# A gated scan with a quantized GEMM: another order of the engines' work in the first twelve steps

### What is the reference?

```python
x  = L0_attn_x                                   # 4 x 2048 x 512, f32
xn = (x - mean(x)) / sqrt(var(x) + 1e-5)         # over the 512 features
# gated recurrence, over the 2048 tokens of each of the 4 sequences
z  = sigmoid(xn @ Wz.T + bz)
h_tilde = xn @ Wh.T + bh
log_a = log(1.0 - z + 1e-08);  b = z * h_tilde
h  = scan of h_t = exp(log_a_t) * h_{t-1} + b_t, from 0
# quantized GEMM
x_q = (bf16(xn) / s_in).astype(float8_e4m3fn)
k_q = (kernel / s_k).astype(float8_e4m3fn)       # 512 x 512
y  = bf16((x_q @ k_q) * (s_in * s_k)) + bias
out = x + h + y
```

### Which lines change?

The arithmetic is the same; what changes is where in each engine's program the work of the first steps stands.

- TensorE: 3 idle transposes stand behind the turn of tile 0 and 3 behind the small transposes, in place of 6 behind the turn of tile 1. The turns of tiles 1, 2 and 3 and of W block 1 get other places. A first quarter (`first_half`: two tiles of the first step, for z or for h) waits for the low part of W only between its first four and its next four matmuls.
- GpSimd: tiles 2 and 3 get their scales one by one and not as a pair; tile 5 goes behind the gate of step 0; one more tile (9) is normalised ahead of the loop. In the loop a block's cast comes one step later in the order, ahead of the tiles of that step.
- VectorE: another order up to step 2, with one more tile measured ahead of the loop, and from there on each tile measured one step earlier. The rounding of the quantized kernel is at steps 3, 4, 6 and 7 in place of 4, 5, 6 and 7.
- ScalarE: scaling and splitting of W block 1 stand earlier; the quantized kernel's first block is scaled ahead of the loop; the casts of xn to fp8 and back run over steps 4 to 12 in place of 4 to 7.
- The DMA turn of group 1 for the GEMM is issued at step 10 in place of 8, and the second load of x for group 1 at step 11 in place of 10.

```diff
--- before.py
+++ after.py
@@ -26,7 +26,6 @@
 E4M3_LEAST = 2.0 ** -6
 E4M3_ROUND = 1.5 * 2.0 ** 20
 E4M3_OVER = 7.33e35
-WARM_UP = 6
 SAFE_S_IN_SQUARED = 2.0 ** -6
 
 
@@ -59,12 +58,12 @@
     BACK_STEP = {k: s for s in range(STEPS) for k in backs(s)}
 
 
-    FIRST_STATS = {3: (9, 10)}
-    FIRST_LOW = {3: (8,), 4: (9, 10)}
-    FIRST_ROUND = {4: (0, 1), 5: (2, 3), 6: (4, 5), 7: (6, 7, 8)}
+    FIRST_STATS = {3: (10,), 4: (11, 12)}
+    FIRST_LOW = {3: (8, 9), 4: (10,)}
+    FIRST_ROUND = {3: (), 4: (0, 1), 5: (2, 3), 6: (4,), 7: (5,), 8: (6, 7), 9: (8,), 10: (9, 10), 11: (11,), 12: (12, 13)}
 
     def stats_at(s):
-        return FIRST_STATS[s] if s in FIRST_STATS else range(s + 7, min(s + 8, TILES))
+        return FIRST_STATS[s] if s in FIRST_STATS else range(s + 8, min(s + 9, TILES))
 
     def low_at(s):
         return FIRST_LOW[s] if s in FIRST_LOW else range(s + 6, min(s + 7, TILES))
@@ -78,12 +77,12 @@
 
 
     LAST_BACK = [BACK_STEP[g * EB + EB - 1] for g in range(G)]
-    Q_STEP = [6, 8] + [LAST_BACK[g - 2] + 1 for g in range(2, G)]
+    Q_STEP = [6, 10] + [LAST_BACK[g - 2] + 1 for g in range(2, G)]
     STORE_STEP = [LAST_BACK[g] + 2 for g in range(G - 1)]
-    AGAIN_STEP = [7, 10] + [LAST_BACK[g - 2] + 3 for g in range(2, G - 2)] + [50, 54]
-
-    KERNEL_SCALE = {3: 0, 4: 1, 5: 2, 6: 3}
-    KERNEL_ROUND = {4: 0, 5: 1, 6: 2, 7: 3}
+    AGAIN_STEP = [7, 11] + [LAST_BACK[g - 2] + 3 for g in range(2, G - 2)] + [50, 54]
+
+    KERNEL_SCALE = {3: 1, 5: 2, 6: 3}
+    KERNEL_ROUND = {3: 0, 4: 1, 6: 2, 7: 3}
 
     with ExitStack() as ctx:
         def sb(name, shape, dt):
@@ -432,16 +431,16 @@
                 links[0] += 1
                 ins.then_inc(rstd_chain, 1)
 
-            def scales_of(t, n=1):
+            def scales_of(t):
                 i, j = t % 4, t % SCALE_SLOTS
-                pool.wait_ge(moments_done, t + n)
-                chain(nc.gpsimd.tensor_scalar(var_eps[:, i:i + n], moments[:, i:i + n, 1], XN_SCALE ** -2,
+                pool.wait_ge(moments_done, t + 1)
+                chain(nc.gpsimd.tensor_scalar(var_eps[:, i:i + 1], moments[:, i, 1:2], XN_SCALE ** -2,
                                               EPS * XN_SCALE ** -2, ALU.mult, ALU.add))
-                chain(nc.gpsimd.tensor_scalar(minus_mean[:, j:j + n], moments[:, i:i + n, 0], -1.0, 0.0,
+                chain(nc.gpsimd.tensor_scalar(minus_mean[:, j:j + 1], moments[:, i, 0:1], -1.0, 0.0,
                                               ALU.mult, ALU.add))
                 pool.wait_ge(rstd_chain, links[0])
-                nc.gpsimd.tensor_tensor(rstd[:, j:j + n], var_eps[:, i:i + n], minus_half[:, 0:n], ALU.pow).then_inc(
-                    rstd_ready, n)
+                nc.gpsimd.tensor_tensor(rstd[:, j:j + 1], var_eps[:, i:i + 1], minus_half[:, 0:1], ALU.pow).then_inc(
+                    rstd_ready, 1)
 
             def normalise(t):
                 i, j = t % 4, t % SCALE_SLOTS
@@ -487,29 +486,26 @@
                 scales_of(t)
                 normalise(t)
 
-            tile(0)
-            tile(1)
-            scales_of(2, 2)
-            normalise(2)
-            normalise(3)
-            tile(4)
-            tile(5)
+            for t in range(5):
+                tile(t)
             scale_w(2)
             gate(0)
+            tile(5)
             tile(6)
             scale_w(3)
             gate(1)
             tile(7)
             gate(2)
             tile(8)
+            tile(9)
             for s in range(EB - 1, STEPS):
                 gate(s)
                 for k in backs(s - 1):
                     add_x(k)
+                if s - 1 in KERNEL_ROUND:
+                    cast_kernel(KERNEL_ROUND[s - 1])
                 for t in stats_at(s):
                     tile(t)
-                if s in KERNEL_ROUND:
-                    cast_kernel(KERNEL_ROUND[s])
                 if s == LAST:
                     for k in backs(s)[:-1]:
                         add_x(k)
@@ -554,11 +550,10 @@
                 nc.scalar.activation(x_hi[:, 0, t], first_bank(t),
                                      ACT.Copy).then_inc(x_hi_ready, 1)
 
-            def scale_w(eb):
+            def scale_w(w, eb):
                 act.wait_ge(row_inv_ready, eb)
-                for w in range(2):
-                    nc.scalar.activation(wnat[:, eb, w], wnat[:, eb, w], ACT.Copy,
-                                         scale=row_inv[:, w, eb:eb + 1]).then_inc(w_scaled_by_act, 1)
+                nc.scalar.activation(wnat[:, eb, w], wnat[:, eb, w], ACT.Copy,
+                                     scale=row_inv[:, w, eb:eb + 1]).then_inc(w_scaled_by_act, 1)
 
             def to_bf(t):
                 act.wait_ge(xn_ready, t + 1)
@@ -624,29 +619,31 @@
             sum_rows(1, 1)
             to_bf(0)
             first_high_part(2)
+            scale_w(0, 1)
+            scale_w(1, 1)
+            split_w(0, 1)
             first_high_part(3)
-            scale_w(1)
+            split_w(1, 1)
             sum_rows(0, 2)
             sum_rows(1, 2)
-            split_w(0, 1)
             to_bf(1)
-            split_w(1, 1)
             gate(0)
             high_part(4)
-            to_bf(2)
             sum_rows(0, 3)
             sum_rows(1, 3)
             split_w(0, 2)
+            to_bf(2)
+            high_part(5)
             gate(1)
-            high_part(5)
             split_w(1, 2)
             to_bf(3)
             to_bf(4)
+            split_w(0, 3)
             high_part(6)
-            split_w(0, 3)
-            high_part(7)
             gate(2)
             split_w(1, 3)
+            high_part(7)
+            scale_kernel(0)
             to_bf(5)
             for s in range(EB - 1, STEPS):
                 gate(s)
@@ -849,50 +846,33 @@
             measure(0)
             measure(1)
             scale_first_w(0)
+            measure(2)
             scale_first_w(1)
             row_unscale(0)
             dve.wait_ge(rows_loaded, 3 * 16)
             v.tensor_copy(bias_row[:], bias_row16[:]).then_inc(bias_row_ready, 1)
-            measure(2)
+            first_low_part(0)
+            split_w_lo(0, 0)
+            first_low_part(1)
             measure(3)
-            split_w_lo(0, 0)
-            first_low_part(0)
-            first_low_part(1)
+            split_w_lo(1, 0)
+            scale_rows(1)
             dve.wait_ge(cols_turned, 1)
             v.tensor_copy(cols[:], py[:, 0, 0, 0:3 * EB]).then_inc(cols_ready, 1)
-            split_w_lo(1, 0)
-            scale_rows(1)
+            first_low_part(2)
             measure(4)
-            first_low_part(2)
+            split_w_lo(0, 1)
             first_low_part(3)
+            split_w_lo(1, 1)
             dve.wait_ge(cols_ready, 1)
             dve.wait_ge(setup, count[0])
             scale_bh(0)
+            scale_bh(1)
+            scale_rows(2)
+            gate(0)
             measure(5)
-            scale_rows(2)
-            scale_bh(1)
-            split_w_lo(0, 1)
-            split_w_lo(1, 1)
-            gate(0)
+            scan(0)
             measure(6)
-            scan(0)
-            scale_rows(3)
-            split_w_lo(0, 2)
-            scale_bh(2)
-            low_part(4)
-            measure(7)
-            gate(1)
-            split_w_lo(1, 2)
-            scan(1)
-            low_part(5)
-            split_w_lo(0, 3)
-            scale_bh(3)
-            low_part(6)
-            gate(2)
-            split_w_lo(1, 3)
-            low_part(7)
-            scan(2)
-            measure(8)
             dve.wait_ge(scales_loaded, 2 * 16)
             v.tensor_scalar(s_scaled[:, 0:1], scales[:, 0:1], XN_SCALE, None, ALU.mult)
             v.tensor_tensor(s_square[:], scales[:, 0:1], scales[:, 0:1], ALU.mult)
@@ -900,6 +880,24 @@
             v.reciprocal(s_inverse[:], s_scaled[:])
             v.tensor_tensor(s_product[:], scales[:, 0:1], scales[:, 1:2], ALU.mult).then_inc(scales_ready, 1)
             chain(v.tensor_scalar(is_safe[:], s_square[:], SAFE_S_IN_SQUARED, None, ALU.is_ge))
+            split_w_lo(0, 2)
+            scale_rows(3)
+            split_w_lo(1, 2)
+            scale_bh(2)
+            low_part(4)
+            gate(1)
+            measure(7)
+            scan(1)
+            low_part(5)
+            split_w_lo(0, 3)
+            scale_bh(3)
+            low_part(6)
+            measure(8)
+            gate(2)
+            split_w_lo(1, 3)
+            low_part(7)
+            scan(2)
+            measure(9)
             safe = v.value_load(is_safe[0:1, 0:1], min_val=0, max_val=1)
             for s in range(EB - 1, STEPS):
                 to_measure, to_split = stats_at(s), low_at(s)
@@ -977,11 +975,16 @@
                 last.then_inc(py_done, 1)
 
             def first_half(w, half):
+
                 tiles = HALVES[half]
                 dst = (pz, ph)[w][:, 0, tiles]
+                pe.wait_ge(w_hi_ready, w + 1)
+                pe.wait_ge(x_hi_ready, tiles.stop)
+                for kb in range(KB):
```

(21 more changed lines are left out.)

### What does the profiler show before the change?

How to read it: one execution, slowest core, us unless ns; L and a number is a source line. 1 busy time by engine, 2 the same in 40 slices (tenths; PEclk the granted TensorE clock), 3 DMA queues, 4 the chain that set the end, 5 groups by cost and what they waited for, 6 DMA issues and landing times.

```text
span 420.4 us, 6528 instructions
## 1 busy us (share of the span) xinstructions
PE 399.4 (95%) x1884; PEld 187.5 (45%) x1884; DVE 336.4 (80%) x510; ACT 333.8 (79%) x544; POOL 321.9 (77%) x402
## 2 busy tenths in 40 slices
PE   2999997999999999999999999999999999999991
PEld 2754443444444444444444444444444444444441
DVE  4696798888888888877787778777877778978985
ACT  3685788799888889888878888888888889979560
POOL 5484678899999998887787778788877786876642
PEclk9999999999999999999999999999999999999998
DMA  8955157598999999999989899999999999999744
GB/s 221 282 173 119 59 100 150 151 187 187 184 247 163 202 245 196 223 191 227 193 200 194 184 199 177 220 193 204 194 203 167 218 180 208 196 190 199 148 101 100
DMA packets 174260, 77.54 MB, mean 184 GB/s; under 512 B 98956, under 2 KB 165004, under 8 KB 174220
## 3 DMA queue, kind: packets, MB, share of 16 engines
q1 hardware_dynamic: 173136, 76.56, 90.1%
q10 hardware_dynamic: 1084, 0.53, 0.5%
HBM read 36.18 MB, written 16.78 MB: 126 GB/s over the span
## 4 chain that ended last, share of the span: by engine, by line
PE 77%; POOL 8%; DVE 7%; ACT 2%; issue 2%; DMA 1%; ACTq 1%; POOLq 0%; DVEq 0%
PE py L976 12%; PE pz L964 11%; PE pz L958 11%; PE pz L959 11%; PE ph L958 11%; PE ph L964 11%; PE ph L959 11%; POOL kq L469 2%; DVE w_natural L800 2%; POOL xn L455 1%; DMA bias_row<-in_L_ffn_bias_dram 1%; POOL rstd L443 1%; POOL a L483 1%; DVE x_again L735 1%; DVE stats L688 1%
## 5 line engine op out<-in xcount | busy, mean ns | idle before, releaser
L958 PE MATMUL ph<-x_hi,w_hi 128*128 128x512 f16 (+1 forms) x264 | 97.8, 373 | 4.3 <-DVE b L786 4.3
L959 PE MATMUL pz<-x_hi,w_lo 128*128 128x512 f16 (+1 forms) x260 | 98.1, 378 | 0.0
L958 PE MATMUL pz<-x_hi,w_hi 128*128 128x512 f16 (+1 forms) x260 | 98.1, 378 | 0.0
L959 PE MATMUL ph<-x_hi,w_lo 128*128 128x512 f16 (+1 forms) x264 | 97.7, 373 | 0.0
L476 POOL TENSOR_TENSOR out_sb<-out_sb,x_again 128x512 f32<-128x512 f32 x56 | 91.4, 1635 | 6.6 <-DMA x_again<-in_L_attn_x_dram 2.5
L744 DVE TENSOR_TENSOR n_lo<-xn,n_hi 128x512 f16<-128x512 f32 x60 | 44.8, 746 | 46.4 <-ACT n_hi L550 46.3
L443 POOL TENSOR_TENSOR rstd<-var_eps,minus_half 128x1 f32<-128x1 f32 (+1 forms) x63 | 76.8, 1220 | 5.3 <-POOL minus_mean L440 0.2
L609 ACT ACTIVATE z<-pz,cols,unscale 128x512 f32<-128x512 f32 x64 | 49.3, 770 | 32.0 <-PE pz L964 32.0
L483 POOL TENSOR_SCALAR a<-one_minus_z 128x512 f32<-128x512 f32 x64 | 39.8, 621 | 39.5 <-ACT one_minus_z L614 37.4
L964 PE MATMUL pz<-x_lo,w_hi 128*128 128x512 f16 (+1 forms) x260 | 66.3, 378 | 0.0
L964 PE MATMUL ph<-x_lo,w_hi 128*128 128x512 f16 (+1 forms) x264 | 66.0, 373 | 0.0
(11 more groups left out here) (85 smaller groups left out, 492.3 us busy)
## 6 DMA issues: line engine op xcount, KB each, us to landing
x_ring<-in_L_attn_x_dram SPq DMA_DIRECT2D x14, 1024.0 KB, 6.0
x_again<-in_L_attn_x_dram SPq DMA_DIRECT2D x56, 256.0 KB, 4.8
out_dram<-out_sb SPq DMA_DIRECT2D x56, 256.0 KB, 4.6
x_ring<-in_L_attn_x_dram SPq DMA_DIRECT2D x16, 256.0 KB, 6.5
out_dram<-x_ring SPq DMA_DIRECT2D x4, 256.0 KB, 4.1
out_dram<-out_sb SPq DMA_DIRECT2D x6, 128.0 KB, 2.6
w_natural<-in_L_attn_Wz_dram SPq DMA_DIRECT2D x8, 64.0 KB, 3.8
w_natural<-in_L_attn_Wz_dram SPq DMA_DIRECT2D x4, 128.0 KB, 4.4
```

The source lines that it names most:

```text
L958: pe.matmul(dst, w_hi[:, w, kb, cut], x_hi[:, slot, tiles, kb], start=(kb == 0), stop=False)
L959: pe.matmul(dst, w_lo[:, w, kb, cut], x_hi[:, slot, tiles, kb], start=False, stop=False)
```

### How long did it take before?

| what | value |
|---|---|
| time, median of 3 runs | 421.69 us (421.08 to 422.62) |
| the profiled execution's own time | 422.21 us |
| its span in the trace | 420.4 us |
| TensorE matmul busy | 399.4 us (95%) |
| VectorE busy | 336.4 us (80%) |
| ScalarE busy | 333.8 us (79%) |
| GpSimd busy | 321.9 us (77%) |
| share of TensorE in the chain that ended last | 77% |

### What did the forecast say?

The prediction took TensorE, busy without a gap from 100 us, to set the end, so early savings arrive whole: 2 us from the start plus 3 us from the rounding, 421.7 - 5 = 416.7 us, range 413.6 to 420.4 us.

### What happened to the run time?

New time over old: 0.9949, so faster.

The changed kernel takes 419.16 us (median of 5 runs, 418.88 to 419.42), the kernel before beside it 421.19 us. The ratio is 0.9949 with a 95% interval of 0.9933 to 0.9964: 2.0 us, or 0.5%, faster. The profiled execution of before (422.21 us) was 1.0 us slower than its median and the one of after (419.17 us) was not, so the two traces differ by 3.0 us in the span, where the medians differ by 2.0 us. In what follows "A beside B" gives a kernel's median beside that of the kernel before in the same session.

What follows compares the result with a forecast made beforehand.

Steps and rivals of the forecast that it cites:

- What the first steps gain or lose arrives whole at the end: TensorE from 100 us on: busy without a gap, so time won or lost in the first steps reaches the end whole.
- The start: First quarter and step 1: 1.4 us from tile 2's turn and its waiting moved out of the way, put at 2 us.
- late turns of tiles 4 to 7: Step 4, in the slower case: turns too late, waits for b growing to some 7 us, 424.4 us; slower had chance 0.08.
- The spread rounding: Quantized kernel, 40 to 70 us: one of four roundings moves into VectorE's empty stretch, 3 of 4.3 us of waits back.
- The earlier measuring: VectorE's early steps: the added early measure named only in the slower case, 424.4 us, with nothing won at the start.
- The two terms: The start, 2 us, and the rounding of the quantized kernel, 3 us, summed to 5 us.

### Why the forecast of 5 us came out as 2.0 us

The main cause is that TensorE's gain in the first steps was cut at step 16, where the DMA turns of the fifth group of tokens did not come forward as far as TensorE did. In the traces TensorE was 4.60 us ahead at step 15 and 3.17 us from step 16 on. (About 1.1 us of both leads belongs to the profiled execution of the kernel before, whose first matmuls ran at half the rate; against an execution of the same code that was as fast as the median they are 3.56 and 2.02 us.) At step 16 TensorE waited 0.64 us for the turned high parts and 0.58 us for the low ones. These turns stood in one queue behind the store of the first group, which waited for an addition on GpSimd until 99.31 us and took 4.41 us to issue, while the high parts had been ready since 98.22 us. With the store alone moved behind the turns the changed kernel took 418.27 us in place of 419.16, and no wait was left there. A second loss, 1.24 us, came ahead of that, from step 1 to step 4. The two together make 2.7 to 2.8 of the 3 us that were missing.

The steps of the forecast, one by one:

- **"What the first steps gain or lose arrives whole at the end", because TensorE is busy without a gap from 100 us on.** This is the step that failed: some 1.5 us of the lead were lost at step 16. A full TensorE has no gap for what it did wait for; it doesn't say how late its inputs may come. In the kernel before, the turned low parts came with nothing to spare: its waits from 100 to 200 us hold one row that says so,

```profile
PEld pz L964 <- DMA x_lo<-n_lo: 0.4, 1, 0.4
```

  a weight load that waited for the turned low parts at that very step. A lead of TensorE over the chain from measuring to the DMA turn had to be waited off there.

- **The start was to give 2 us.** At step 1 it did: 1.99 us against the execution of the kernel before that ran like its median. (Against the profiled one it was 3.05 us; the 1.06 us more lie in that execution, whose first quarter took 2.56 us, 14.57 to 17.13 us, where it takes 1.31 us in the other and in the changed kernel.) It named the right operands: the turn of tile 2 is out of the way. But the sum took the 2 us as kept, and that failed too: 1.24 us were lost by step 4. About 0.8 us of this was for W's low part from VectorE at step 3, of which the forecast says nothing, and 0.4 us for the turned tiles 6 and 7, whose second turn was issued at 34.35 us where it had been at 34.43; late turns of tiles 4 to 7 were among its reasons for a slower end, but not in its sum. How much of the 1.24 us would have reached the end wasn't run by itself.

- **The spread rounding was to give back 3 of the 4.3 us of waits for b.** In the whole change the waits fell to 1.8 us, and the lead grew by 2.8 us from step 4 to step 15, so the size was about right, but by luck, as most of it had another cause. With the rounding left where it was, the earlier start and the earlier measuring alone brought the waits down to 2.4 us and the lead up by 2.2 us from step 4 to step 15. The moved rounding adds some 0.6 us to that. Alone it gave nothing at the end: 421.75 us beside 421.63, ratio 1.0011 (0.9988 to 1.0033). Its waits for b fell from 4.3 to 2.9 us, and TensorE then waited 1.8 us at step 12. With that wait taken away, by issuing the GEMM's turn later, TensorE waited 1.8 us at step 16 and the time stayed (421.74 us). What stood in its way there was the data: with the rounding moved alone the last high part for step 16 was ready at 106.68 us, as before (106.57 us).

- **The earlier measuring was counted as added work on VectorE, a cost.** In the traces it goes with the gain: in the whole change that last high part was ready at 98.22 us, 8.3 us earlier, of which the lead of TensorE's steps is a part, and each tile is normalised one step earlier. The measuring was not changed by itself, so its share is not shown.

- **The two terms added.** They don't: the start with the earlier measuring alone took 1.4 us off (420.20 beside 421.63 us, ratio 0.9968), the rounding alone nothing, and both together 2.0 us.

The rival reading, that VectorE's long scans held step 16 back (VectorE was 95.81% busy there), fell. With the store moved the scans were as long and VectorE 96.33% busy, and the wait was gone. With GpSimd's tile put ahead of its addition the scans were short again and VectorE 81% busy, and the kernel took 424.78 us, with a wait of 3.75 us at step 16, because the store, and the turns behind it, came later still.

### What carries over to other kernels?

A busy share of 100% on the engine that sets the end is no promise that time saved ahead of it arrives. Before summing, follow the feeding chain of the next stages (here measure, normalise, split, turn) and see how far each of its transfers can come forward; a single wait of a few tenths in the full stretch is a sign that there is no slack. When TensorE is brought forward, look at the order of its DMA queue: a store that waits for a slow engine holds up the loads and turns behind it, and moving one entry by one step was worth 0.8 to 0.9 us here, and nothing that could be told from none in the kernel before, whose data came later. And take a lead read from two traces for a lead of two executions: here two executions of the same start differed by 1.06 us at step 1, as much as half of the whole gain.

### What did the runs show of the hardware beyond that?

VectorE's scan (512 columns, two SBUF inputs a and b) took 1.28 us in the kernel before and 2.16 to 2.20 us in 16 successive steps of the changed kernel (98 to 187 us). The two timelines show what starts first, GpSimd's addition, 0.15 us ahead of the scan:

```profile
121.22 1.27 POOL L475 TENSOR_TENSOR out_sb<-out_sb,x_again 128x512 f32<-128x512 f32 x1
```

```profile
121.37 2.20 DVE L797 TENSOR_TENSOR_SCAN w_natural<-a,zero,b 128x512 f32<-128x512 f32 x1
```

In the kernel before the scan was first, at 120.01 us for 1.28 us, and GpSimd's tiny 128x1 power, 0.15 us behind it, took 1.48 us, where it takes 0.55 us with no scan beside it. So of the two the one that starts second takes longer. The Trainium skill, "SBUF — State Buffer", section "Who interferes with whom", says that a VectorE instruction with two SBUF inputs contends with a GpSimd instruction that reads SBUF, and that "Issue order, not op shape, decides who blocks"; the trace agrees, with 1.28 against 2.20 us. It did not set the time here: with the store moved behind the turns the scans still took 2.16 to 2.20 us, and TensorE was busy without a gap from 100 to 200 us.

At the start, matmuls of 256 columns follow each other by 0.21 us in the profiled execution of the kernel before (14.57 to 14.78 us) up to the turn of tile 3 at 17.13 us, and by 0.11 us after it; in the changed kernel they come by 0.11 us from the first one, at 11.93 us. The granted clock reads 1.00 in the stretches from 10 us on in both. By the Trainium skill, "TensorE: Matmul & The Clock Gate", section "Wait — 56ns, not 53.3ns?", a matmul of N columns starts N ÷ 1.2 GHz behind the one before at the lower clock, and N ÷ 2.4 GHz and a little more at the higher, which for 256 columns are 0.213 and 0.109 us, an estimate from that page; the trace agrees with both. So the first spacing is that of the lower of TensorE's two levels, 1.2 GHz, and the second that of the higher, 2.4 GHz; the granted clock of the stretches doesn't tell them apart here. The moved transposes are not all of the difference: the kernel before with only the store of the first group moved has the same start, and in its profiled execution these matmuls come by 0.11 us from the first one, at 14.91 us. With the rounding moved instead, behind the same start, they came by 0.21 us in both traces; all four traces with the changed start have 0.11 us. What decides between the two isn't shown.
